# In every other step of the first attention, the second gate term is added by TensorE in the logits' PSUM bank

**Profiler page.** How to read it: one execution, slowest core, us unless ns; L and a number is a source line. 1 busy time by engine, 2 the same in 40 slices (tenths; PEclk the granted TensorE clock), 3 DMA queues, 4 the chain that set the end, 5 groups by cost and what they waited for, 6 DMA issues and landing times.

```text
span 1903.4 us, 39272 instructions; the slowest of 8 cores (1889.3 to 1903.4 us)
## 1 busy us (share of the span) xinstructions
PE 1492.5 (78%) x13024; PEld 754.7 (40%) x13024; DVE 1169.7 (61%) x2158; ACT 1273.5 (67%) x1699; POOL 511.6 (27%) x1054
## 2 busy tenths in 40 slices
PE   0467997678888888888888885459788589888987
PEld 0123443444444444444444443124233234343443
DVE  2235467989989998999998996322433343423214
ACT  1254656888989989898988996013222568787990
POOL 1000002444444444444444444222433100000000
PEclk9989998989999999999999998789999589999988
DMA  9721502111011011101111010860200513131302
GB/s 188 95 51 34 125 4 85 55 52 28 29 34 45 29 44 35 30 27 39 41 35 44 29 34 23 147 118 1 45 1 0 106 32 106 36 101 24 95 18 70
DMA packets 137528, 101.52 MB, mean 53 GB/s; under 512 B 107747, under 2 KB 122211, under 8 KB 137078
## 3 DMA queue, kind: packets, MB, share of 16 engines
q1 hardware_dynamic: 121302, 84.20, 17.0%
q0 software_dynamic: 16032, 14.81, 5.4%
HBM read 67.65 MB, written 20.97 MB: 47 GB/s over the span
## 4 chain that ended last, share of the span: by engine, by line
PE 26%; ACT 17%; DVE 16%; issue 14%; POOL 7%; DMA 3%; SPq 1%; DVEq 0%; POOLq 0%; ACTq 0%
ACT E L175 9%; DVE Sx L184 8%; PE pBb L164 6%; PE pS L166 4%; PE pYb L171 4%; ACT EB L175 3%; ACT Gt L175 3%; PE pqb L164 3%; PE pY L171 3%; PE pB L164 3%; DVE ro L184 2%; POOL Q L184 2%; PE pL L166 2%; POOL K L184 2%; PE pD L164 1%
## 5 line engine op out<-in xcount | busy, mean ns | idle before, releaser
L184 DVE TENSOR_TENSOR Sx<-pL,Gt 128x512 f32<-128x512 f32 x1024 | 649.2, 682 | 75.0 <-PE pL L166 41.8
L175 ACT ACTIVATE E<-Sx 128x1024 bf16<-128x1024 f32 x512 | 541.7, 1058 | 51.0 <-DVE Sx L184 48.6
L171 PE MATMUL pY<-V,E 128*128 128x129 bf16 x4096 | 310.9, 222 | 88.9 <-ACT E L175 77.4
L175 ACT ACTIVATE EB<-pS,cst 128x1024 bf16<-128x1024 f32 (+1 forms) x320 | 296.6, 988 | 82.7 <-PE pS L166 80.2
L175 ACT ACTIVATE Gt<-pD 128x512 bf16<-128x512 f32 x512 | 304.4, 594 | 39.1 <-PE pD L164 37.3
L171 PEld LDWEIGHTS pY<-V,E 128*128 128x128 bf16 x4096 | 240.4, 98 | 197.5 <-issue 197.5
L164 PE MATMUL pD<-Qn,K 128*128 128x256 bf16 x1024 | 197.4, 274 | 45.1 <-ACT Gt L175 39.4
L166 PE MATMUL pL<-Q,K 64*128 64x256 bf16 x2048 | 203.2, 277 | 10.0 <-DVE Sx L184 9.9
L175 ACT ACTIVATE qb<-pqb 128x512 bf16<-128x512 f32 x64 | 38.2, 598 | 202.0 <-PE pqb L164 202.0
L184 DVE TENSOR_TENSOR ro<-pqb,x 128x512 f32<-128x512 f32 x64 | 44.2, 692 | 171.1 <-ACT qb L175 53.3
L171 PE MATMUL pYb<-V,EB 128*128 128x65 bf16 x2176 | 134.7, 202 | 10.0 <-DVE EB L184 4.8
(11 more groups left out here) (149 smaller groups left out, 1953.4 us busy)
## 6 DMA issues: line engine op xcount, KB each, us to landing
x<-xN SPq DMA_DIRECT2D x32, 512.0 KB, 4.5
x<-x SPq DMA_DIRECT2D x32, 512.0 KB, 3.2
out<-x SPq DMA_DIRECT2D x16, 512.0 KB, 2.6
x<-fker SPq DMA_DIRECT2D x3, 2048.0 KB
x<-WoT SPq DMA_DIRECT2D x2, 2048.0 KB
xn<-xn SPq DMA_DIRECT2D x16, 256.0 KB, 2.1
w_q<-WqT POOLq DMA_DIRECT2D x2, 1024.0 KB, 21.6
w_k<-WkT POOLq DMA_DIRECT2D x2, 1024.0 KB, 44.4
```

The source lines that it names most:

```text
L171: q.add(lambda e: e.matmul(out, lhsT, rhs, start=first, stop=last, skip_group_check=True))
L175: q.add(lambda e: e.activation(out, in_, func, **kw))
L184: q.add(lambda e: e.tensor_tensor(out, a, b, op))
```

**Timings so far.**

| | us |
|---|---|
| median of 3 runs (1903.51 to 1906.38) | 1904.44 |
| the profiled execution | 1904.92 |
| its span on the slowest core (1889.3 to 1903.4 over the cores) | 1903.4 |
| TensorE busy in the span | 1492.5 (78%) |
| ScalarE busy | 1273.5 (67%) |
| VectorE busy | 1169.7 (61%) |
| GpSimd busy | 511.6 (27%) |

**Computes.**

```python
L1 = einsum('bhnd,bhmd->bhnm', l2norm(q1), l2norm(k1)) * cos_scale
L2 = einsum('bhnd,bhmd->bhnm', l2norm(q2), l2norm(k2)) * cos_scale
G = tanh(delta_gain * (L1 - L2))
A1 = softmax(L1 + G)
A2 = softmax(L2 - G)
y = einsum('bhnm,bhmd->bhnd', A1 - lambda_full * A2, v)
y = rmsnorm(y) * subln_weight * (1 - LAMBDA_INIT)
x = x + y @ Wo.T + bo
x = x + ffn(layernorm(x))
```

**Modification.** In odd steps the second bank of logits is left open: its first product starts the accumulation, and a further TensorE product with the negated identity (`nident`, 128x128) adds `-G`. VectorE then makes only the first sum of that step, and the exponential becomes two instructions of 512 columns, the second half from PSUM first, then the first half from `Sx`. The bank is released for the next logits by that first exponential (`P_tok`), and a gate buffer also by the new product (`A_tok`). Even steps keep their form. The identity is loaded once and negated on VectorE before the stage. The layer norms of the background are applied on VectorE in all units.

```diff
+    nident = sb("nident", (128, 128), BF16, s2a)
...
+    i_tok = sl_c[0].start(po, nident[:, :], di["ident"])
+    ve.wait(i_tok)
+    ts(ve, nident[:, :], nident[:, :], -1.0, OP.mult)
+    pe.wait(c2_tok, ve.done())
...
     def after_a(n, y_toks):
 
         last = n == NTB // 2 - 1
-        q = ve if last else ac
+        q = ve
...
+    def on_pe(s):
+
+        return s % 2 == 1
+
     def step_L(s):
...
-        pe.wait(S_tok.get(s - 2))
+        pe.wait(S_tok.get(s - 2), P_tok.get(s - 2))
...
+            if on_pe(s):
+                pe.add(lambda e, s=s, cs=cs, js=js, h=h, qsl=qsl, jj=jj: e.matmul(
+                    pL[2 * (s % 2) + 1][:, cs], K[64:128, h, js], Q[64:128, h, qsl],
+                    start=jj == 0, stop=False, tile_position=(64, 0), skip_group_check=True))
...
+    def step_A(s):
+
+        if not 0 <= s < NS or not on_pe(s):
+            return
+        pe.wait(G_tok[s])
+        mm_in(pe, pL[2 * (s % 2) + 1][:, :], nident[:, :], Gt[s % G_RING][:, :], False, True)
+        A_tok[s] = pe.done()
...
     def step_tanh(s):
...
-        ac.wait(D_tok[s], S_tok.get(s - G_RING))
+        ac.wait(D_tok[s], S_tok.get(s - G_RING), A_tok.get(s - G_RING))
...
         tt(ve, sx[:, 0, :], pL[2 * (s % 2)][:, :], gt[:, :], OP.add)
-        tt(ve, sx[:, 1, :], pL[2 * (s % 2) + 1][:, :], gt[:, :], OP.subtract)
+        if not on_pe(s):
+            tt(ve, sx[:, 1, :], pL[2 * (s % 2) + 1][:, :], gt[:, :], OP.subtract)
...
     def step_exp(s):
         if not 0 <= s < NS:
             return
-        ac.wait(S_tok[s], Y_tok.get(s - E_RING))
-        act(ac, E[s % E_RING][:, :, :, :], Sx[s % S_RING][:, :, :], AF.Exp)
+        e = E[s % E_RING]
+        ac.wait(Y_tok.get(s - E_RING))
+        if on_pe(s):
+            ac.wait(A_tok[s])
+            act(ac, e[:, 1, :, :], pL[2 * (s % 2) + 1][:, :], AF.Exp)
+            P_tok[s] = ac.done()
+            ac.wait(S_tok[s])
+            act(ac, e[:, 0, :, :], Sx[s % S_RING][:, 0, :], AF.Exp)
+        else:
+            ac.wait(S_tok[s])
+            act(ac, e[:, :, :, :], Sx[s % S_RING][:, :, :], AF.Exp)
...
         elif k == 2:
             step_Y(s - 2)
             step_Y(s - 1)
+        step_A(s + 1)
         if s >= 0:
             bg.step(3)
```

More of the change, by code:

```diff
@@ L281, in build_program @@
     dram_in("sinbs", (128, T))
-    for w in ("tri", "perm", "blk"):
+    for w in ("tri", "perm", "blk", "ident"):
         dram_in(w, (128, 128))
@@ L683, in build_program @@
     ac.add(lambda e: e.preload_act_table_set("exp_and_others"))
-    pe.wait(c2_tok)
+    i_tok = sl_c[0].start(po, nident[:, :], di["ident"])
+    ve.wait(i_tok)
+    ts(ve, nident[:, :], nident[:, :], -1.0, OP.mult)
+    pe.wait(c2_tok, ve.done())
     for ap, val in ((lora[0][0:96, :], 1.0), (lora[0][96:128, :], 0.0), (lora[1][0:96, :], 1.0),
@@ L881, in build_program @@
     NS = len(units) * NKS
-    L_tok, D_tok, G_tok, S_tok, E_tok = {}, {}, {}, {}, {}
+    L_tok, D_tok, G_tok, S_tok, E_tok, A_tok, P_tok = {}, {}, {}, {}, {}, {}, {}
     Y_tok, y_evac, yn_tok, qn_tok, yt_tok, zz_tok = {}, {}, {}, {}, {}, {}
@@ L906, in step_L @@
             mm(pe, pL[2 * (s % 2)][:, cs], K[0:64, h, js], Q[0:64, h, qsl], True, True, (0, 0))
-            mm(pe, pL[2 * (s % 2) + 1][:, cs], K[64:128, h, js], Q[64:128, h, qsl], True, True,
-               (64, 0))
-        L_tok[s] = pe.done()
+            if on_pe(s):
[3 more added lines that the diff above has]
+            else:
+                mm(pe, pL[2 * (s % 2) + 1][:, cs], K[64:128, h, js], Q[64:128, h, qsl], True, True,
+                   (64, 0))
+        L_tok[s] = pe.done()
+    def step_A(s):
[4 more added lines that the diff above has]
+        A_tok[s] = pe.done()
     def step_D(s):
@@ L1050, in build_program @@
     for ap in (pL[0], pL[1], pL[2], pL[3]):
-        state["banks"].add(ap[:, :], s_last)
+        state["banks"].add(ap[:, :], E_tok[NS - 1])
     po.wait(Y_tok[NS - 1], s_last, E_tok[NS - 1], yt_tok[len(units) - 1], yn_tok[len(units) - 1])
@@ L1365, in _host_prep @@
     com["perm"] = pm
+    com["ident"] = np.ascontiguousarray(np.eye(128, dtype=f))
     com["blk"] = (idx[:, None] // 64 == idx[None, :] // 64).astype(f)
```

**Forecast.** The prediction took VectorE and ScalarE as nearly full, with VectorE holding up background steps. The period would fall from 109 to 102 us, 56 us in all, less 8 for costs: 1856 us, range 1825 to 1890.

**Effect.** The kernel now needs 1.1% less time.

The changed kernel is faster by 1.1%: ratio 0.989 to the kernel before, 95% interval [0.9866, 0.9914]. That is 21 us where the forecast was 48, and it lies in the range of 1825 to 1890 us.

What follows compares the result with a forecast made beforehand.

Steps and rivals of the forecast that it cites:

- VectorE sets the steps with background: First attention, steps with background: VectorE's own work passes a step, additions 682 ns each plus copies, statistics and background additions.
- With VectorE out of the way the period falls from 109 to 102 us, 56 us in all: First attention, period of 64 steps: 7 us less with VectorE relieved, about 8 times over 879 us, before deductions.
- TensorE's fuller steps, the later release and the identity's load together cost 8 us: Deduction of 8 us for TensorE's fuller background steps, the exponential's later bank release and the identity's load at the start.
- Two half exponentials cost about what one whole did: ScalarE, 32 split exponentials per period: records overlap, so halves cost about one whole; ScalarE ends near 95 to 98 us.
- The normalizations save ScalarE their time and cost VectorE little: Four background normalizations per period: ScalarE loses them at 1.24 us each, VectorE takes them at 0.81 us each.
- The way to the other side: TensorE sets the background steps, 1950 us: Rival, background steps: products add 6.8 us per period, split 4, normalizations save 5; 6 us a period; slower given 0.08.

**Why the prediction was half right.**

The main cause of the measured 1.1%: taking additions off VectorE freed the steps with background work (output projection and feed-forward products of finished units), but TensorE stood right behind VectorE there, ScalarE was nearly full in all other steps, and the change put its new work on exactly these two engines. With the relief alone (products and split exponentials left out, the background's layer norms on VectorE) the kernel took 1859.77 us, 46 us less than before. The products and the split exponentials took 25 us of that back (ratios 0.9759 and 0.989), and 21 us remained. Against the forecast of 48 us (56 less 8 for costs), about 10 us were missing from the relief and about 17 us from the costs.

- *VectorE sets the steps with background.* Right. Before the change VectorE was busy 55.3 of the 61.6 us that each period spends on 34 steps with background products, and when the kernel before was given four more VectorE instructions per period (the norms alone moved there) this stretch grew to 63.8 us and the kernel to 1912.83 us.

- *With VectorE out of the way the period falls from 109 to 102 us, 56 us in all.* This step failed. With neither the products nor the split exponentials the period was 103.8 us; with both it is 106.4 us. The forecast read 1.42 us per step from ScalarE's timeline and took all the rest of the period for background that VectorE holds up; for what stands behind VectorE it had the engines' busy times over the whole period, where 99 us of TensorE would still fit into 102. These came out about as forecast (TensorE 98.6 us, ScalarE 97.3, VectorE 84.5 for 80, since records of sums overlap and 32 fewer of them took away 18.4 us, not 21.8). The two stretches have different limits. With background, TensorE was busy 55.5 of 61.6 us before, as much as VectorE; with VectorE relieved and no new products the stretch still took 59.0 us, TensorE busy 54.5 of them. Without background, the 30 steps took 47.3 us before, not 30 x 1.42 = 42.6, and ScalarE was busy 45.7 of them, so only 1.6 us were to be had there without shortening ScalarE's own work. Averages hid both.

- *TensorE's fuller steps, the later release and the identity's load together cost 8 us.* Too small: this is the term of the sum that was mis-sized. Leaving out only the 256 products gave a ratio of 0.980 against 0.989, so they cost about 17 us by themselves. The duration was right, 0.21 us each in the timeline: one pair of starts is 742.17 and 742.38 us, at a granted clock of 1.00, and a step with background takes 1.97 us with the product and 1.75 without. The Trainium skill, in "TensorE: Matmul & The Clock Gate", section "Back-to-back issue gap", gives 518 cycles for 512 columns at 2.4 GHz, an isolated gap of 216 ns, and the trace agrees with that; the about 131 ns that the section gives for a sustained stream do not show here. The forecast had TensorE nearly full in steps with background and yet took off little for it. What was missed is that 17 of the 32 products per period stand in the stretch that TensorE already fills: it gave back 1.8 us of their 3.6 when they were left out. Fewer background products with everything else of the change kept (24 per period left out) shortened the same stretch from 60.4 to 57.1 us and the kernel to 1862.17 us, which shows TensorE as its limit directly. The later release of the bank does not show there: with one exponential per step and the bank released at once that stretch stayed at 60.7 us. Nor does the identity's load: the stage's first sums and exponentials come at 296.1 us before and 296.5 us after, as a mean of the cores.

- *Two half exponentials cost about what one whole did.* Nearly, and not where it counts. From tanh to tanh the odd step takes 1.48 us and the even one 1.42 us. On 15 odd steps without background that is 0.9 us per period; with one exponential per step and the bank released at once the 30 steps without background took 44.8 us instead of 46.0, and the kernel 1874.33 us. That is about 10 us in all. The Trainium skill, in "ScalarE: Activation LUTs", section "What ACT_TABLE_LOAD costs", says that an activation with immediate scale and bias has a fixed part of 186 ns and that activations back to back overlap by about 93 ns; by that page, as an estimate, a second instruction would cost 93 ns. The trace has 60 ns: tanh records of 0.60 us start 0.48 us ahead of the next instruction, an overlap of 0.12 us.

- *The normalizations save ScalarE their time and cost VectorE little.* Right, but only together with the rest. With the norms back on ScalarE the changed kernel had a ratio of 0.995, so moving them is worth 11 of the 21 us; moved alone in the kernel before they made it 0.4% slower. Of four per period only one lies where ScalarE is nearly full; three lie in the background stretch, which VectorE held before the change. The additions that the change took off VectorE made the room that the norms then used.

- *The way to the other side: TensorE sets the background steps, 1950 us.* Its engine was the right one after the change, its starting point was wrong. VectorE, not TensorE, held these steps at 61.6 us before, so the products came on top of a shorter stretch and not of the old one, and leaving them out gave back 2.8 us per period as a mean, not 6.8. Its 4 us per period for the split took whole records (2 x 594 - 1058 ns), where the distance between starts shows 0.06 us, 32 x 0.06 = 1.9 us.

How the two costs overlap was not taken apart further: products and split left out one at a time give 17 and 10 us, left out together 25 us, which agree within the intervals.

**What to carry to other kernels.**

Cut a period into stretches by what runs in them and look for the two fullest engines in each one, not in the average: relief of one engine is worth little more than the distance to the next, and work moved to that next engine is paid for there. Judge the added cost of a split instruction by the distance between the starts on an engine that never idles, and ask for each moved instruction in which stretch it lands. Two moves can depend on each other: here the norms lost time alone and brought half of the gain once VectorE had room.

**What was not expected of the hardware.**

- A normalization of 1024 columns on VectorE, f32 to bf16, took 0.875 us on average in one period of the changed kernel, where the four after the stage took 0.81 us. The average hides two cases: in each of seven periods three took 0.79 to 0.81 us and the last one 1.08 us. That one ran beside a multiplication on GpSimd (`Qn`, 256 columns) which itself took 1.06 us:

```profile
L184 DVE TENSOR_TENSOR Sx<-pL,Gt 128x512 f32<-128x512 f32 x97 | 63.4, 685 | 18.2 <-PE pL L166 13.9 <-PE pL L916 2.4 <-ACT E L175 0.3
...
L191 DVE TENSOR_SCALAR xn<-x,st 128x1024 bf16<-128x1024 f32 x4 | 3.5, 875 | 2.5 <-POOL st L184 2.5
...
694.54 1.08 DVE L191 TENSOR_SCALAR xn<-x,st 128x1024 bf16<-128x1024 f32 x1
695.03 1.06 POOL L184 TENSOR_TENSOR Qn<-Q,gs 128x256 bf16<-128x256 bf16 x1
```

  Of the 64 `Qn` multiplications on this core eight took 1.06 us, seven of them beside such a normalization, and the others about 0.61 us; with the norms moved alone none ran beside a normalization, and all normalizations took 0.79 to 0.81 us. So wherever the two met, both took longer; by what means was not looked for. The sums (685 ns, 682 before) hardly changed. VectorE also stands still 2.5 us per period for the statistics that GpSimd finishes, which the sums behind it in its order must wait out; whether that costs time was not tried.
